# A four-layer graph network: residual adds of the dense sweep moved off the matrix engine to ScalarE, VectorE and adding DMAs

## The chip, the cores and the metric

The kernel runs on one core of one Trainium2 chip. The metric is the device time of one execution in microseconds (us); lower is better.

## What is computed

There are 50000 nodes with 128 features each and 12500 edges (fp32). Four layers follow each other, each with a pre-norm and a residual:

```
h = relu(layernorm(x));  x = x + attention(h, edges)
h = relu(layernorm(x));  x = x + (h + mlp([h, segment_sum(edge_mlp(h))]))
h = relu(layernorm(x));  x = x + gamma*layernorm(mlp(h + unit(weighted_sum(h, edges)))) + beta
h = relu(layernorm(x));  x = x + [h, segment_mean(h, edges)] @ W_out.T + b_out
```

An edge only adds to its target's row, so most nodes get no message.

## The kernel before

**First part, the sparse work.** The edges are gathered, 4 x 128 at a time, in five passes (attention scores, then one pass for each layer's messages). Each pass ends in an indirect adding DMA from GpSimd (`scatter`, L549, issue at L555) into a table in DRAM: `sum_attention` (S0), `sum_edge_mlp` (S1), `sum_weighted` (S2), `sum_mean` (S3). This part is untouched.

**Second part, the dense sweep.** It runs once over all nodes, in NG = 98 groups of 512 nodes: 128 partitions x U = 4 nodes each, 128 features, so a tile of one group is 128 x 512 fp32, 256 KB. For each group it computes all four layers from x and the four tables. Every engine has a function for one slot (`act_slot`, `pe_slot`, `dve_slot`, `sp_slot`), and `slots` (L376) issues them for s = 0, 1, 2 ...: a straight start, a hardware loop of 8 slots a turn, a straight end. In slot s an engine works on group s - lag at each stage: lag 0 for the first two layers, LB = 2 and LB + 1 for the third layer's input and hidden product, LC = 4 for its norm, LD = 5 for the fourth layer's input, LF = 6 for the output. The order inside a slot is the order of the code. All waits are semaphores; the constants in `D_COUNTS` (L326) are how many buffers each tile has.

What belongs to one group, with the lines that the text speaks of:

- SP: `fetch` (L472) loads x, S0, S1 and S2 (four DMAs); S3 is loaded at L494; `store` (L476, L481) writes the finished `o` to the output.
- VectorE: `attend` (L1410, L1412) adds x and S0 to x1. `bn` (L1407) and L1445 take the statistics of 16 tiles of 128 features for four norms at once, and L1449 to L1453 make variances of them (`var`). L1463 adds beta. L1467 to L1471 make scale and shift (`rs`). L1476 is the first norm, x1 -> xn1. L1481 adds the third layer's scaled product to x1 (`x3`). L1493 adds the weighted message to h2 (`comb`). L1502 joins the product in PSUM bank 7 with the mean message to the output `o` (`osb`).
- ScalarE: squares of S2's rows (L762), the root (L606), the norms of the third and fourth layer (L779), and the copies and ReLUs from PSUM (L600, L603).
- TensorE: transposes (L1000), the products with the weights (L1012, L811, L1026, L1041, L1050), a bias of three bf16 rows (L814, L1037), and adds by a product with the identity: L1010 adds x1, the last residual, into bank 7; L1024 adds h1, transposed back, into bank 2; L1052 adds S1's rows.

The two identity products that the change touches are these:

```
pe.matmul(pb[:, 7, :], ident[:, :], B("x1", n), start=False, stop=False, skip_group_check=True)
pe.matmul(bank(2)[:, u, :], B("hT1", n)[:, u, :], ident[:, :], start=False, stop=False,
```

Where the trace names a tile by its place, `rows_src` is x1, s2 or s3, `rows_dst` and `rows_val` the other tiles of the sweep.

## Time and profile before

| | |
|---|---|
| time, median of 3 runs | 3000.63 us (2997.26 to 3002.98) |
| the profiled execution's own time | 2984.57 us |
| its span | 2982.8 us |
| busy over the span | PE 78%, weight loads 50%, VectorE 72%, ScalarE 47%, GpSimd 42% |
| first instruction of the dense sweep | at 1837.95 us of the span |
| granted TensorE clock, mean | 0.897 |

The profile gives each engine's busy time as a share of the span, and this kernel has two stages with different limits, so such shares say little; the stretch of the dense sweep has to be read by itself. TensorE's busy time and its weight loads (PEld) overlap. "Issue" is idle time of an engine for which the profile shows no other cause.

### The profile page before, as it was taken

The page shows a single profiled execution, that of the slowest core. Times are in us where ns is not written, and L with a number is a line of the kernel's source. Part 1 is how long each engine was busy: PE and PEld are TensorE (multiplying, and loading weights), DVE is VectorE, ACT ScalarE, POOL GpSimd, SP SyncE. Part 2 cuts the span into 40 slices and gives each one's busy share as a digit, 9 for nine tenths or more (in the row PEclk, how much of TensorE's full clock was granted, in tenths as well). Part 3 has the DMA queues.
Part 4 walks back from the last instruction along what each step waited for, and adds up shares of the span by engine and source line. Part 5 has one row for each costly group of instructions (what it writes and reads, how often), then busy time and mean ns, then how long its engine had stood idle before and what let it go on. Part 6 is the DMA issues. An engine that isn't in the chain of part 4 may idle for free.

```text
span 2982.8 us, 40858 instructions
## 1 busy us (share of the span) xinstructions
PE 2330.2 (78%) x10930; PEld 1504.5 (50%) x10930; DVE 2152.7 (72%) x8542; ACT 1403.6 (47%) x3992; POOL 1247.4 (42%) x1013
## 2 busy tenths in 40 slices
...
GB/s 184 178 194 158 111 90 117 96 75 106 144 150 130 72 53 135 175 158 80 41 46 54 52 51 103 145 132 144 141 138 145 132 145 137 141 142 137 145 134 40
DMA packets 396496, 354.13 MB, mean 119 GB/s; under 512 B 33062, under 2 KB 308249, under 8 KB 396313
## 3 DMA queue, kind: packets, MB, share of 16 engines
...
q14 instruction: 135, 1.11, 0.1%
...
## 4 chain that ended last, share of the span: by engine, by line
PE 41%; POOL 22%; issue 13%; DVE 10%; DMA 9%; ACT 5%; SPq 0%; DVEq 0%; POOLq 0%; ACTq 0%
PE pb L1041 6%; POOL sum_weighted L555 4%; POOL sum_mean L555 4%; PE pb L1000 4%; DMA sum_attention<-area,idxO 3%; POOL sum_attention L555 3%; PE pb L1010 3%; POOL rows_val L525 3%; PE pb L1024 3%; PE pb L811 3%; PE pb L1052 3%; POOL sum_edge_mlp L555 3%; PE pb L1050 3%; POOL rows_dst L525 3%; PE pb L1012 3%
## 5 line engine op out<-in xcount | busy, mean ns | idle before, releaser
L779 ACT ACTIVATE rows_dst<-rows_src,rows_val 128x128 f32<-128x128 f32 x784 | 311.6, 482 | 6.0 <-DVE rows_val L1471 5.9
L603 ACT ACTIVATE area<-pb 128x512 f32<-128x512 f32 (+1 forms) x175 | 88.2, 533 | 403.8 <-DMA sum_attention<-area,idxO 213.9
L1407 DVE BATCH_NORM_STATS2 rows_val<-rows_src 128x6 f32<-128x128 f32 x1176 | 246.2, 278 | 15.2 <-issue 11.8
L1041 PE MATMUL pb<-w,rows_dst 128*128 128x256 f32 x784 | 221.7, 405 | 0.0
L555 POOL DMA_INDIRECT sum_attention<-area,idxO x100 | 158.5, 1585 | 119.9 <-DMA sum_attention<-area,idxO 77.9
L1000 PE MATMUL pb<-ident,rows_dst 128*128 128x128 f32 x1176 | 177.9, 274 | 36.0 <-DVE rows_dst L1476 31.9
L600 ACT ACTIVATE rows_dst<-pb 128x512 f32<-128x512 f32 x196 | 115.1, 587 | 171.0 <-PE pb L1000 171.0
L814 PE MATMUL pb<-bias_parts,ones 3*128 3x512 bf16 x246 | 97.8, 398 | 123.7 <-ACT hTA L600 114.6
L555 POOL DMA_INDIRECT sum_mean<-area,idxO x100 | 160.2, 1602 | 56.0 <-issue 27.7
L606 ACT ACTIVATE sd<-mv,eps 128x4 f32<-128x4 f32 (+1 forms) x125 | 37.1, 297 | 311.2 <-DVE mv L1078 311.1
L555 POOL DMA_INDIRECT sum_edge_mlp<-area,idxO x100 | 164.3, 1643 | 42.9 <-issue 28.6
L555 POOL DMA_INDIRECT sum_weighted<-area,idxO x100 | 159.5, 1595 | 45.7 <-issue 30.8
L1000 PEld LDWEIGHTS pb<-ident,rows_dst 128*128 128x128 f32 x1176 | 140.4, 141 | 48.9 <-DVE rows_dst L1476 34.6
L1024 PE MATMUL pb<-ident,rows_dst 128*128 128x128 f32 x784 | 161.6, 288 | 0.0
L1041 PEld LDWEIGHTS pb<-w,rows_dst 128*128 128x128 f32 x784 | 133.0, 189 | 54.5 <-issue 44.4
L806 PE MATMUL pb<-ident,wA 128*128 128x128 f32 x400 | 70.3, 305 | 114.0 <-ACT wB L613 47.2
L1026 PE MATMUL pb<-wn,rows_dst 128*128 128x128 f32 x784 | 151.6, 275 | 0.0
L1269 DVE TENSOR_SCALAR sel<-keys_all,keyD 128x512 f32<-128x512 uint16 x300 | 132.3, 502 | 22.9 <-PE pb L956 22.8
L814 PEld LDWEIGHTS pb<-bias_parts,ones 3*128 3x128 bf16 x246 | 22.3, 91 | 228.9 <-ACT hTA L600 120.7
L1024 PEld LDWEIGHTS pb<-ident,rows_dst 128*128 128x128 f32 x784 | 118.6, 191 | 22.2 <-issue 22.2
L1493 DVE SCALAR_TENSOR_TENSOR rows_dst<-rows_src,rows_val,rows_dst 128x128 f32<-128x128 f32 x392 | 111.6, 347 | 23.8 <-ACT rows_dst L779 22.8
L1052 PEld LDWEIGHTS pb<-ident,rows_val 128*128 128x128 f32 x784 | 103.9, 193 | 47.3 <-issue 47.3
...
## 6 DMA issues: line engine op xcount, KB each, us to landing
...
rows_dst<-in_x SPq DMA_DIRECT2D x98, 256.0 KB, 2.6
rows_val<-sum_edge_mlp SPq DMA_DIRECT2D x98, 256.0 KB, 3.6
rows_src<-sum_mean SPq DMA_DIRECT2D x98, 256.0 KB, 4.2
```

The source lines that it names most:

```text
L525: pool.indirect_dma_start(out=buf[:, u, 0:width], out_offset=None, in_=table_ap, in_offset=at(col_of(idx, g, u))).then_inc(ph[name, g % 4] ...
L555: pool.indirect_dma_start(out=table_ap, out_offset=at(col_of(idxO, g, u)), in_=y[g % 2][:, u, 0:width], in_offset=None, compute_op=ALU.add ...
L600: return act.activation(o, i, ACT.Relu, bias=bias)
L779: ins = act.activation(o[:, u, :], i[:, u, :], func, scale=m[:, 2, t:t + 1], bias=m[:, 3, t:t + 1])
L814: pe.matmul(pb[:, b, :], ones16[0:3, :], parts3[:, at_:at_ + C].unsqueeze(1).broadcast_to([3, U, C]), start=True, stop=False, skip_group_c ...
L1000: last = pe.transpose(bank(b)[:, u, :], tiles[:, u, :], ident[:, :])
L1024: pe.matmul(bank(2)[:, u, :], B("hT1", n)[:, u, :], ident[:, :], start=False, stop=False, skip_group_check=True)
L1026: last = pe.matmul(bank(2)[:, u, :], B("u1", n)[:, u, :], wn2[:, :], start=False, stop=True, skip_group_check=True)
L1041: last = pe.matmul(pb[:, 5 + k, 2 * C * u:2 * C * (u + 1)], B("u2", n)[:, 2 * k + u, :], w2[:, :], start=False, stop=True, skip_group_chec ...
L1052: last = pe.matmul(bank(1)[:, u, :], B("s1", n)[:, u, :], ident[:, :], start=False, stop=True, skip_group_check=True)
L1269: ins = ts(sel[:, u, :], kd, col_of(key, g, u), None, ALU.is_equal)
L1407: ins = v.bn_stats(st16[g][:, tile0 + u, :], tiles[:, u, 0:C])
```

## The change

Only the dense sweep changes.

- The last residual is no longer added by TensorE. As soon as x1 holds the first three layers (`x3`), SP stores it to the output (`keep`), and GpSimd later adds `o`, the rest of the fourth layer, to the output in DRAM by an adding DMA.
- x + S0 is no longer computed by VectorE. SP loads x straight into x1, and GpSimd adds S0 to it by an adding DMA; the buffers x and s0 go.
- The first norm with its ReLU is made by ScalarE (`h1`), no longer by VectorE with the ReLU after the transpose.
- h1 is added to x1 by VectorE (`x1h`), no longer by TensorE.
- On ScalarE and TensorE some steps move between slots: the squares from lag 2 to lag 1, u1 from lag 0 to lag 1, and the transpose of h2 and its copy from lag 2 to lag 3. On VectorE `comb` goes from lag 2 to lag 3 and stands between the statistics and the variances; the output (L1502 before) stands ahead of x3.
- `both_products` and `per_tile` are helpers that issue what stood there before, without the identity product.

The core of the diff:

```diff
         assert TURNS > 2
-        D_COUNTS = dict(s2=8, x1=8, s3=8, xn1=2, xn4=2, h2=2, hT1=2, hT2=2, hT4=2, u1=2, u2=2,
-                        o=4, x=4, s0=4, s1=4, squares=1)
+        D_COUNTS = dict(s2=8, x1=8, s3=8, h1=2, xn4=2, h2=2, hT1=2, hT2=2, hT4=2, u1=2, u2=2,
...
+        dn4 = [place(f"dn4_{k}", 2, U) for k in range(2)]
-        dd = phase_sems("d", "x1a var sd rs xn1 t1 h1 hid1 u1 m1 x2 sq norm h2 comb cT cTs hid2 u2 h2p x3 "
+        dd = phase_sems("d", "var sd rs h1 t1 hT1 hid1 u1 m1 x1h x2 sq norm h2 comb cT cTs hid2 u2 h2p x3 "
+        d_x = [sem(f"rows_in{k}") for k in range(4)]
+        d_sum = [sem(f"rows_sum{k}") for k in range(4)]
+        d_kept = [sem(f"rows_kept{k}") for k in range(4)]
...
-                for name, t in (("x", x), ("s0", S0), ("s1", S1), ("s2", S2)):
-                    sp.dma_start(B(name, n), rows_of(t, base_of(n))).then_inc(d_in[n.residue % 4], 16)
-
-            def store(n):
-                hold(dd["osb"], n.number + 1)
+                if n.from_number(8):
+                    hold(d_kept[n.residue % 4], n.quarter * 16 - 16)
+                    hold(dd["xn4"], n.number - 7)
+                if n.from_number(4):
+                    hold(d_sum[n.residue % 4], n.quarter * 16)
+                sp.dma_start(B("x1", n), rows_of(x, base_of(n))).then_inc(d_x[n.residue % 4], 16)
+                if n.from_number(4):
+                    hold(dd["hid1"], n.number - 3)
+                sp.dma_start(B("s1", n), rows_of(S1, base_of(n))).then_inc(d_in[n.residue % 4], 16)
+                if n.from_number(8):
+                    hold(dd["comb"], n.number - 7)
+                sp.dma_start(B("s2", n), rows_of(S2, base_of(n))).then_inc(d_in[n.residue % 4], 16)
+
+            def keep(n):
+                hold(dd["x3"], n.number + 1)
+                if n.from_number(4):
+                    hold(d_out[n.residue % 4], n.quarter * 16)
                 if isinstance(n.number, int) and n.number == NG - 1:
                     for k in range(4):
                         sp.wait_ge(d_out[k], 16 * len(range(k, NG - 1, 4)))
-                sp.dma_start(rows_of(out, base_of(n)), B("o", n)).then_inc(d_out[n.residue % 4], 16)
+                sp.dma_start(rows_of(out, base_of(n)), B("x1", n)).then_inc(d_kept[n.residue % 4], 16)
 
...
-                    if n.from_number(4):
-                        hold(dd["x1a"], n.number - 3)
-                        hold(dd["hid1"], n.number - 3)
-                    if n.from_number(8):
-                        hold(dd["comb"], n.number - 7)
...
+            def pool_slot(g, now):
+                if (n := g(0)) is not None:
+                    hold(d_x[n.residue % 4], nth(n))
+                    pool.dma_start(B("x1", n), rows_of(S0, rows_at_base(n)), accum_op=ALU.add)\
+                        .then_inc(d_sum[n.residue % 4], 16)
+                if (n := g(PO)) is not None:
+                    hold(d_kept[n.residue % 4], nth(n))
+                    hold(dd["osb"], n.number + 1)
+                    pool.dma_start(rows_of(out, rows_at_base(n)), B("o", n), accum_op=ALU.add)\
+                        .then_inc(d_out[n.residue % 4], 16)
+
+            PO = LF + 2
+            slots(pool, pool_slot, NG - 1 + PO, 2)
...
-                if (n := g(LB)) is not None:
+                if (n := g(1)) is not None:
...
-
+                if (n := g(LB + 1)) is not None:
+                    act.wait_ge(dd["cT"], n.number + 1)
+                    cp(B("hT2", n), bank(3)).then_inc(dd["cTs"], 1)
+                if (n := g(1)) is not None:
+                    act.wait_ge(dd["hid1"], n.number + 1)
+                    relu(B("u1", n), bank(1), bn1c[:, 0:1]).then_inc(dd["u1"], 1)
+                act.wait_ge(dd["rs"], now.number + 1)
+                if (n := g(0)) is not None:
+                    norm(B("h1", n), B("x1", n), 0, ACT.Relu).then_inc(dd["h1"], 1)
                 if (n := g(LB + 1)) is not None:
                     act.wait_ge(dd["hid2"], n.number + 1)
                     relu(B("u2", n), bank(4), b1c[:, 0:1]).then_inc(dd["u2"], 1)
...
-                act.wait_ge(dd["rs"], now.number + 1)
+                if (n := g(LD)) is not None:
+                    norm(B("xn4", n), B("x1", n), 3 * U, ACT.Identity).then_inc(dd["xn4"], 1)
                 if (n := g(LB)) is not None:
                     norm(B("h2", n), B("x1", n), U, ACT.Relu).then_inc(dd["h2"], 1)
-                if (n := g(LD)) is not None:
-                    norm(B("xn4", n), B("x1", n), 3 * U, ACT.Identity).then_inc(dd["xn4"], 1)
                 if (n := g(0)) is not None:
                     act.wait_ge(dd["t1"], n.number + 1)
-                    relu(B("hT1", n), bank(0)).then_inc(dd["h1"], 1)
+                    cp(B("hT1", n), bank(0)).then_inc(dd["hT1"], 1)
                 if (n := g(LD)) is not None:
                     act.wait_ge(dd["t4"], n.number + 1)
                     relu(B("hT4", n), bank(3)).then_inc(dd["h4"], 1)
-                if (n := g(0)) is not None:
-                    act.wait_ge(dd["hid1"], n.number + 1)
-                    relu(B("u1", n), bank(1), bn1c[:, 0:1]).then_inc(dd["u1"], 1)
-                if (n := g(LB)) is not None:
-                    act.wait_ge(dd["cT"], n.number + 1)
-                    cp(B("hT2", n), bank(3)).then_inc(dd["cTs"], 1)
 
...
+                if (n := g(LB + 1)) is not None:
+                    pe.wait_ge(dd["comb"], n.number + 1)
+                    if (nd := g(LD + 1)) is not None:
+                        pe.wait_ge(dd["h4"], nd.number + 1)
+                    tr(3, B("h2", n)).then_inc(dd["cT"], 1)
                 if (n := g(LD + 1)) is not None:
                     pe.wait_ge(dd["h4"], n.number + 1)
                     if n.from_number(1):
                         pe.wait_ge(dd["osb"], n.number)
                     bias_rows(7, b_out3)
-                    pe.matmul(pb[:, 7, :], ident[:, :], B("x1", n), start=False, stop=False, skip_group_check=True)
...
-                    bias_rows(2, b_n2)
-                        pe.matmul(bank(2)[:, u, :], B("hT1", n)[:, u, :], ident[:, :], start=False, stop=False,
...
-                    last.then_inc(dd["m1"], 1)
+                    per_tile(2, B("u1", n), wn2[:, :], b_n2).then_inc(dd["m1"], 1)
                 if (n := g(0)) is not None:
-                    pe.wait_ge(dd["xn1"], n.number + 1)
-                    tr(0, B("xn1", n)).then_inc(dd["t1"], 1)
+                    pe.wait_ge(dd["h1"], n.number + 1)
+                    tr(0, B("h1", n)).then_inc(dd["t1"], 1)
...
+                    both_products(5, B("u2", n)).then_inc(dd["h2p"], 1)
...
-                    pe.wait_ge(dd["h1"], n.number + 1)
+                    pe.wait_ge(dd["hT1"], n.number + 1)
...
-                if (n := g(LB)) is not None:
-                    pe.wait_ge(dd["comb"], n.number + 1)
-                    if (nd := g(LD)) is not None:
-                        pe.wait_ge(dd["h4"], nd.number + 1)
-                    tr(3, B("h2", n)).then_inc(dd["cT"], 1)
...
-            def attend(n):
-                v.wait_ge(d_in[n.residue % 4], loads_due(n))
-                tt(B("x1", n), B("x", n), B("s0", n), ALU.add).then_inc(dd["x1a"], 1)
...
+                if (n := g(LB)) is not None:
+                    v.wait_ge(dd["m1"], n.number + 1)
+                    v.wait_ge(dd["x1h"], n.number + 1)
+                    tt(B("x1", n), bank(2), B("x1", n), ALU.add).then_inc(dd["x2"], 1)
+                if (n := g(0)) is not None:
+                    v.wait_ge(d_sum[n.residue % 4], nth(n))
+                    ins = bn(par, 0, B("x1", n))
+                if (n := g(LB)) is not None:
...
+                if (n := g(LB + 1)) is not None:
+                    v.wait_ge(dd["h2"], n.number + 1)
+                    for u in range(U):
+                        ins = stt(out=B("h2", n)[:, u, :], in0=B("s2", n)[:, u, 0:C], scalar=rr8[:, 2 * n.residue, u:u + 1],
+                                  in1=B("h2", n)[:, u, :], op0=ALU.mult, op1=ALU.add)
+                    ins.then_inc(dd["comb"], 1)
+                v.wait_ge(dd["chain"], now.number * 4 + count)
...
                 if (n := g(LB + 1)) is not None:
                     tt(B("x1", n), B("x1", n), over_rows(beta_b[:, :]), ALU.add)
-                if (n := g(-1)) is not None:
-                    attend(n)
+                if (n := g(1)) is not None:
...
                 v.wait_ge(dd["sd"], now.number + 1)
-                c(v.reciprocal(m[:, 2, :], sd16[par][:, :]))
-                if nb is not None:
-                    v.wait_ge(dd["norm"], nb.number + 1)
-                    tt(dn4[:, 0, :], nr4[nb.residue % 2][:, :], dn4[:, 0, :], ALU.add)
+                ins = v.reciprocal(m[:, 2, :], sd16[par][:, :])
+                if (n := g(LB)) is not None:
+                    v.wait_ge(dd["norm"], n.number + 1)
+                    half_den = dn4[n.residue % 2][:, 0, :]
+                    ins = tt(half_den, nr4[n.residue % 2][:, :], half_den, ALU.add)
+                c(ins)
                 stt(out=m[:, 3, :], in0=m[:, 4, :], scalar=-0.5, in1=m[:, 2, :], op0=ALU.mult, op1=ALU.mult)\
                     .then_inc(dd["rs"], 1)
-                v.wait_ge(dd["rs"], now.number + 1)
-                if n0 is not None:
+                if (n := g(LB)) is not None:
+                    v.reciprocal(rr8[:, 2 * n.residue:2 * n.residue + 2, :], dn4[n.residue % 2][:, :, :])
+                if (n := g(LF)) is not None:
+                    v.wait_ge(dd["o4"], n.number + 1)
+                    v.wait_ge(d_in3[n.residue], n.turn * 16 + 16)
+                    if n.from_number(4):
+                        v.wait_ge(d_out[n.residue % 4], n.quarter * 16)
                     for u in range(U):
+                        ins = stt(out=B("o", n)[:, u, :], in0=B("s3", n)[:, u, :],
+                                  scalar=rr8[:, 2 * n.residue + 1, u:u + 1], in1=bank(7)[:, u, :],
+                                  op0=ALU.mult, op1=ALU.add)
+                    ins.then_inc(dd["osb"], 1)
+                if (n := g(LC)) is not None:
                     for u in range(U):
                     ins.then_inc(dd["x3"], 1)
...
+                if (n := g(0)) is not None:
+                    v.wait_ge(dd["h1"], n.number + 1)
+                    tt(B("x1", n), B("h1", n), B("x1", n), ALU.add).then_inc(dd["x1h"], 1)
+                assert count == 4
```

VectorE, one slot in the middle of the sweep, from the add of beta to `comb`, before:

```order
L1463 TENSOR_TENSOR rows_src<-rows_src,beta_b 128x512
L1412 TENSOR_TENSOR rows_src<-rows_dst,rows_val 128x512 [waits d_in1]
L1467 RECIPROCAL rows_val<-rows_val 128x16 [waits d_sd]
L1470 TENSOR_TENSOR rows_val<-rows_val 128x4 [waits d_norm,d_chain]
L1471 SCALAR_TENSOR_TENSOR rows_val<-rows_val 128x16
L1476 TENSOR_SCALAR rows_dst<-rows_src,rows_val 128x128 [waits d_rs]
L1476 TENSOR_SCALAR rows_dst<-rows_src,rows_val 128x128 x3
L1481 SCALAR_TENSOR_TENSOR rows_src<-pb,rows_val,rows_src 128x128 x4
L1487 RECIPROCAL rows_val<-rows_val 128x8
L1493 SCALAR_TENSOR_TENSOR rows_dst<-rows_src,rows_val,rows_dst 128x128 [waits d_h2,d_chain]
L1493 SCALAR_TENSOR_TENSOR rows_dst<-rows_src,rows_val,rows_dst 128x128 x3
```

The same stretch of the slot now, to the first add of the next slot (`comb` stands ahead of it, between the statistics and the variances):

```order
L1482 TENSOR_TENSOR rows_src<-rows_src,beta_b 128x512
L1486 TENSOR_SCALAR rows_val<-rows_src 128x4 [waits d_in3]
L1488 TENSOR_SCALAR rows_val<-rows_src 128x4
L1490 RECIPROCAL rows_val<-rows_val 128x16 [waits d_sd]
L1494 TENSOR_TENSOR rows_val<-rows_val 128x4 [waits d_norm]
L1496 SCALAR_TENSOR_TENSOR rows_val<-rows_val 128x16 [waits d_chain]
L1499 RECIPROCAL rows_val<-rows_val 128x8
L1506 SCALAR_TENSOR_TENSOR rows_dst<-rows_src,rows_val,pb 128x128 [waits d_out2,d_in36,d_o4]
L1506 SCALAR_TENSOR_TENSOR rows_dst<-rows_src,rows_val,pb 128x128 x3
L1512 SCALAR_TENSOR_TENSOR rows_src<-pb,rows_val,rows_src 128x128 x4
L1518 TENSOR_TENSOR rows_src<-rows_dst,rows_src 128x512 [waits d_h1]
L1448 TENSOR_TENSOR rows_src<-pb,rows_src 128x512 [waits d_x1h,d_m1]
```

The full-tile add with its wait for the loads (L1412) and the norm (L1476, 4 instructions) are gone, and a full-tile add with a wait for `h1` (L1518) stands at the end of the slot.

ScalarE, one slot from the root to the next root's squares, before:

```order
L606 ACTIVATE rows_val<-rows_val,eps 128x16 [waits d_var]
L600 ACTIVATE rows_dst<-pb,b1c 128x512 [waits d_hid2]
L779 ACTIVATE rows_dst<-rows_src,rows_val 128x128 [waits d_rs]
L779 ACTIVATE rows_dst<-rows_src,rows_val 128x128 x7
L600 ACTIVATE rows_dst<-pb 128x512 [waits d_t1]
L600 ACTIVATE rows_dst<-pb 128x512 [waits d_t4]
L600 ACTIVATE rows_dst<-pb,bn1c 128x512 [waits d_hid1]
L603 ACTIVATE rows_dst<-pb 128x512 [waits d_cT]
L762 ACTIVATE rows_val<-rows_src 128x128 [waits d_in3]
L762 ACTIVATE rows_val<-rows_src 128x128 x3
```

Now:

```order
L636 ACTIVATE rows_val<-rows_val,eps 128x16 [waits d_var]
L633 ACTIVATE rows_dst<-pb 128x512 [waits d_cT]
L630 ACTIVATE rows_dst<-pb,bn1c 128x512 [waits d_hid1]
L795 ACTIVATE rows_dst<-rows_src,rows_val 128x128 [waits d_rs]
L795 ACTIVATE rows_dst<-rows_src,rows_val 128x128 x3
L630 ACTIVATE rows_dst<-pb,b1c 128x512 [waits d_hid2]
L795 ACTIVATE rows_dst<-rows_src,rows_val 128x128 x8
L633 ACTIVATE rows_dst<-pb 128x512 [waits d_t1]
L630 ACTIVATE rows_dst<-pb 128x512 [waits d_t4]
L801 ACTIVATE rows_dst,rows_val<-rows_src 128x128 [waits d_in3]
L801 ACTIVATE rows_dst,rows_val<-rows_src 128x128 x3
L805 ACTIVATE rows_val<-rows_val 128x4 [waits d_sq]
```

The norms go from 8 instructions of 128 x 128 to 12, the first 4 of them directly behind the wait for `rs`, and two copies that stood at the end of the slot (`hid1`, `cT`) now stand ahead of that wait.

## Rows read from the trace of the kernel before

**Rows 1.** Stretches of the sweep and of the last scatter-adds: busy us (x instructions), TensorE clock, DMA share.
```profile
2100.00:2900.00 800.00, 795.92 (x4377) 547.15 (x4377) 760.44 (x3255) 536.59 (x1626) 0.00 (x0) 1.00 0.42 140
2900.00:2983.00 83.00, 71.72 (x375) 47.21 (x373) 67.22 (x296) 48.96 (x142) 0.00 (x0) 0.99 0.12 45
1829.00:1838.00 9.00, 0.00 (x0) 0.00 (x0) 0.05 (x1) 0.00 (x0) 6.18 (x4) 0.50 0.33 29
```
**Rows 2.** Groups of instructions by line, 2100 to 2900 us: busy, mean ns | idle before.
```profile
L779 ACT ACTIVATE rows_dst<-rows_src,rows_val 128x128 f32<-128x128 f32 x562 | 223.2, 482 | 4.2 <-DVE rows_val L1471 4.2
L1407 DVE BATCH_NORM_STATS2 rows_val<-rows_src 128x6 f32<-128x128 f32 x852 | 178.2, 278 | 14.2 <-issue 11.8
...
L1024 PE MATMUL pb<-ident,rows_dst 128*128 128x128 f32 x565 | 116.6, 288 | 0.0
...
L1010 PE MATMUL pb<-rows_src,ident 128*128 128x512 f32 x142 | 79.9, 645 | 0.0
...
L1476 DVE TENSOR_SCALAR rows_dst<-rows_src,rows_val 128x128 f32<-128x128 f32 x284 | 79.1, 342 | 2.6
...
L1412 DVE TENSOR_TENSOR rows_src<-rows_dst,rows_val 128x512 f32<-128x512 f32 x54 | 36.9, 684 | 0.0
...
L1412 DVE TENSOR_TENSOR rows_src<-rows_dst 128x512 f32<-128x512 f32 x17 | 11.6, 683 | 0.0
```
**Rows 3.** TensorE in order of time, 2400 to 2412 us: start, us, instruction.
```profile
2400.39 0.39 PE L814 MATMUL pb<-bias_parts,ones 3*128 3x512 bf16 x1
...
2408.51 0.38 PE L814 MATMUL pb<-bias_parts,ones 3*128 3x512 bf16 x1
2408.82 1.12 PE L1010 MATMUL pb<-rows_src,ident 128*128 128x512 f32 x2
2409.79 1.05 PE L1012 MATMUL pb<-wout,rows_dst 128*128 128x128 f32 x8
2410.68 1.02 PE L811 MATMUL pb<-rows_dst,w 128*128 128x512 f32 x2
2411.63 0.39 PE L814 MATMUL pb<-bias_parts,ones 3*128 3x512 bf16 x1
```
**Rows 4.** Who waited for whom, 2100 to 2900 us: total us, times, longest.
```profile
ACT rows_dst L600 <- PE pb L1000: 121.1, 71, 1.8
ACT rows_dst L600 <- PE pb L1052: 82.0, 71, 1.2
...
ACT rows_dst L600 <- PE pb L811: 52.2, 71, 0.8
...
DVE rows_dst L1493 <- ACT rows_dst L779: 13.3, 43, 0.6
DVE rows_val L1407 <- issue: 11.8, 9, 1.4
```
**Rows 5.** DMA issues, 2100 to 2900 us: KB each, median us to landing; the queue's share.
```profile
q1 hardware_dynamic: 61159, 111.65, 41.8%
...
rows_dst<-in_x SPq DMA_DIRECT2D x71, 256.0 KB, 2.6
...
out_x<-rows_dst SPq DMA_DIRECT2D x70, 256.0 KB, 2.0
...
rows_dst<-sum_attention SPq DMA_DIRECT2D x18, 256.0 KB, 2.9
```
**Rows 6.** GpSimd, the last four scatter-adds of 64 KB each.
```profile
1829.14 1.55 POOL L555 DMA_INDIRECT sum_mean<-area,idxO  x1 [2.48 <-DMA sum_mean<-area,idxO]
...
1834.69 1.54 POOL L555 DMA_INDIRECT sum_mean<-area,idxO  x1 [0.30 <-issue]
```
**Rows 7.** VectorE where the sweep begins and ends.
```profile
1837.95 0.24 DVE L1401 MEMSET rows_val<- 128x96 f32 x2 [29.38 <-DMA sum_mean<-area,idxO]
...
1844.39 0.69 DVE L1412 TENSOR_TENSOR rows_src<-rows_dst 128x512 f32<-128x512 f32 x1 [6.17 <-DMA rows_src<-sum_weighted]
...
2979.04 1.12 DVE L1502 SCALAR_TENSOR_TENSOR rows_dst<-rows_src,rows_val,pb 128x128 f32<-128x128 f32 x4 [1.74 <-PE pb L1012]
```

113 lines of the change are left out of this document (38 added, 75 removed).

## The prediction

> **What bounds the kernel now.** Only the dense sweep changes, so I first read the busy time by stretches. Between 2100 and 2900 us TensorE is busy for 795.92 of 800 us at a granted clock of 1.00, VectorE for 760.44, ScalarE for 536.59, GpSimd for nothing [rows 1]. Then the groups by line in the same stretch: a line issued once a slot stands there 71 times (54 + 17 for the add of x and S0) [rows 2]. So a slot takes 800/71 = 11.27 us. The order of time shows it more closely: from one bias row behind L811 to the transposes and back, TensorE's products start directly behind each other [rows 3], and the reader should see that no idle time is written there. The waits say the same from the other side: every large wait in this stretch is ScalarE's for TensorE (121.1 + 82.0 + 52.2 us), while VectorE's own are 13.3 us for ScalarE and 11.8 us of "issue", 9 times, once a turn of the loop [rows 4]. TensorE bounds the sweep, and VectorE is only 5% behind it. So whatever TensorE loses beyond 0.55 us a slot is of use only if VectorE loses too.
>
> **TensorE.** L1010 is removed: it starts at 2408.82 and the next line starts at 2409.79, 0.97 us [rows 3]. L1024 is removed: four products of 128 x 128, which I price by the four of L1012 beside it, 2409.79 to 2410.68, 0.89 us [rows 3]. (By its own group L1024 reads 116.6/71 = 1.64 us [rows 2], but those spans overlap their neighbours, so the start-to-start time is the one to take.) What is moved, the transpose of h2 and the two helpers, issues the same products. TensorE needs 795.92/71 = 11.21 - 0.97 - 0.89 = **9.35 us** a slot.
>
> **VectorE.** The first norm L1476 goes: 79.1/71 = 1.11 us. The add L1412 goes: (36.9 + 11.6)/71 = 0.68 us. An add of the same tile size comes (h1 to x1); I take 0.68 us for it, by the same rows [rows 2]. Everything else is only reordered. VectorE needs 760.44/71 = 10.71 - 1.11 = **9.60 us** a slot. Of its idle time of 0.56 us a slot, the wait of L1493 for ScalarE (13.3/71 = 0.19 us) should go, since `comb` now takes an h2 of the slot before. The loop's branch (11.8/71 = 0.17 us) stays. The rest, 0.2 us of short waits inside its own chain, goes in part because `comb` now fills the wait behind the statistics: I keep 0.08 us. That gives **9.85 us**.
>
> **ScalarE.** Four more instructions like L779, at 223.2/568 = 0.39 us each (8 in a slot, 71 slots; the trace shows 562 of them) [rows 2]: 536.59/71 = 7.56 + 1.57 = **9.13 us** a slot. It has waited 3.60 us a slot for TensorE [rows 4], so 0.7 us of slack remains. The moves of hid1 and cT to the next slot, ahead of the wait for `rs`, put products there that have long been ready. New is the ring var, root, rs, h1, transpose, copy, product: the add x1h waits for h1, but with the output and x3 (2 x 4 instructions of some 0.26 us, 2 us) ahead of it, and h1's four norms take 1.6 us.
>
> **DMA and GpSimd.** SP issues five transfers a slot (x, S1, S2, S3, keep) where it issued six. GpSimd issues two adding ones. Plain transfers of 256 KB cost the 16 engines 0.418 x 800 / (6 x 71) = 0.785 us each [rows 5]. An adding transfer of a whole tile does not occur before, and I bound it. From below: no dearer than a plain one, 0.785 us of the engines, and nothing for GpSimd. From above: four scatter-adds of 64 KB, which carry the same 256 KB. They keep the engines busy for 0.33 x 9 = 2.97 us and GpSimd for 6.18 us [rows 1], and from the first issue to the last landing they take 1837.95 - 1829.14 = 8.8 us [rows 6, 7]. They are 512 pieces of 512 B where the new one is 128 of 2 KB, like one scatter-add in number of rows; so I take the issue of one, 1.55 us, and about 1.6 us of the engines. Then GpSimd is busy for 3.1 us and the engines for 5 x 0.785 + 2 x 1.6 = 7.1 us of a slot of 9.85. From above it would be 12.4 and 9.9 us: both are rivals below.
>
> Latency is covered. SP's load of group n + 1 stands in its queue behind `keep` of group n - 6, which waits for the x3 that VectorE makes near the end of slot n - 2; the sum is needed at the start of slot n + 1, two slots or 19.7 us later. In that time lie the load (2.6 us [rows 5]) and the adding transfer, 8.8 us at the upper bound: 11.4 us. If that cover were gone, every microsecond over 19.7 would be divided over the three slots that this ring spans. On GpSimd the output's add of group n - 8 stands behind the wait for x of group n; it waits for nothing else that is late, and VectorE needs its buffer only two slots later. A load is queued behind `keep`, which also waits for the output's add of four groups earlier.
>
> The Trainium skill, DMA: Bandwidth & Descriptors, section "Anatomy of one DMA", fits a GpSimd transfer as 2.0 us plus its bytes over 436 GB/s. As an estimate that is 2.6 us for 256 KB, where the upper bound from the rows is 8.8 us; both lie under the cover, so the sum comes out the same.
>
> **The sum.** 98 slots x (11.24 - 9.85) us = 136 us, with 11.24 us as the slot between the loop's turns (2411.63 less 2400.39, the same instruction) [rows 3]. Less: the first slot now waits for x and then for the sum. VectorE began 1844.39 - 1837.95 = 6.4 us behind the last scatter-add [rows 7]; I add 4 us. The end now has an adding transfer where a store landed in 2.0 us [rows 5]: 2 us. The net is **-130 us**, so 2984.57 - 130 = 2854.6 us for the profiled execution. That execution lies 16 us under the median of the three runs, 3000.63 us; against the median the forecast is **2870 us**.
>
> **Rivals.**
>
> 1. *TensorE was not the wall; VectorE with its fixed waits was.* VectorE's 95% speaks for it. Then the slot is 9.60 + 0.56 = 10.16 us, the gain 98 x 1.08 - 6 = 100 us: 2900 us. Against it stand the starts without gaps [rows 3] and ScalarE's 3.6 us of waits for TensorE [rows 4]. The Trainium skill, Perfetto Trace Analysis, section "Identifying the Most-Contended Engine", calls matmul busy time a poor measure of headroom and asks for the weight loads' share; that is 547.15 of 800 us, 68% [rows 1], and by it this rival would be the case. Chance 0.12.
> 2. *ScalarE becomes late.* It has one queue of 23 instructions a slot with waits on both other engines. If 1.3 us of waits stay beside its 9.13 us, the slot is 10.4 us: 98 x 0.84 - 6 = 76 us, 2925 us. For it speaks that h1 now passes through ScalarE twice and TensorE once between two slots; against it the 3.6 us that it idles now. Chance 0.12.
> 3. *The adding transfers load the DMA engines.* At the upper bound, 9.9 us of a slot of 9.85, loads come late and the slot becomes some 10.9 us: 98 x 0.34 - 6 = 27 us, 2973 us. Chance 0.06.
> 4. *GpSimd becomes the bound (slower).* If an adding transfer is issued in pieces of 512 B like the scatter-adds, each takes GpSimd 6.2 us and two take 12.4 us a slot; it decides from 5.6 us each on. Then the slot is 12.4 us: 98 x 1.16 + 6 = +120 us, 3120 us. For it: every adding transfer in this trace moves 512 B pieces, at 1.55 us for 128 rows. Against: the rows of the new one are 2 KB and lie together. Chance 0.07.
> 5. *A colder TensorE* is no rival of its own: in the last 83 us it is busy for 71.72 us, 86%, and still has a clock of 0.99 [rows 1]; it will be busy for 95%.
>
> **How the numbers follow.** My forecast, 9.85 us a slot, has 0.63; its own bounds are a VectorE without any wait beyond the branch (9.6 to 9.7 us, -154 us, 2846 us) and one that keeps 0.4 us of them (10.0 us, -115 us, 2886 us). The range takes in rivals 1 and 2: 2842 to 2926 us, which leaves out 0.13 and what I have not thought of. 0.2%, 6 us, is about what a measurement of this kernel can tell from no change. Faster by more than that are the forecast, rivals 1 to 3: 0.63 + 0.12 + 0.12 + 0.05 = 0.92, with 0.01 of rival 3 near no change; slower is rival 4, 0.07; 0.01 is left for the same.
>
> **What would show it.** In the profile after: VectorE at 97% and more of a slot of 9.8 to 9.9 us, TensorE at 95% with short waits for VectorE, ScalarE at 93%, L1010 and L1024 gone, DMA share near 0.7, no wait of VectorE for the sum. Wrong would be: a slot over 10.1 us; ScalarE without gaps (rival 2); a wait for a DMA ahead of the first statistics (rival 3); GpSimd's two issues filling the slot (rival 4). If VectorE's instructions next to GpSimd's issues are longer than before, 0.28 us for one of L1407 [rows 2], the price of GpSimd's work is on VectorE and I have not counted it.

## The result, and the profile after

The changed kernel takes 2886.23 us (median of 4 runs, 2881.02 to 2898.14), the kernel before 2998.95 us (4 runs, 2994.07 to 3002.98): a ratio of 0.963, 95% interval 0.9597 to 0.9664. The forecast was 2870 us with a range of 2842 to 2926. The profiled execution is the slowest of the four, 2898.14 us with a span of 2896.6.

The sweep is what the change touches. It begins at 1857.7 us, with the memset ahead of the first slot, and lasts to the end of the span: 1038.9 us, against 2982.8 - 1837.95 = 1144.9 us before, **106 us less**. The phases ahead of it are the same code; in this execution they took 20 us more. In the twelve profiles of the experiments the sweep begins between 1845 and 1862 us. The comparisons below are therefore made on the sweep, each measured from its first memset. They are good to about 2 us: the second slot takes 8.2 us in some profiles (here, `turn16`, `dve_straight`) and 6.2 to 6.5 us in others (`noloop`, the three with a part undone), for a reason that the runs do not show.

Busy time by stretches, as in [rows 1]. The columns are TensorE, its weight loads, VectorE, ScalarE and GpSimd (busy us, instructions), the granted clock, the DMA share and GB/s. The first stretch answers to the first of [rows 1], the second, four slots, lies within one turn of the loop:

```profile
2100.00:2800.00 700.00, 683.54 (x3615) 458.47 (x3615) 652.06 (x2912) 625.61 (x1874) 120.86 (x139) 0.99 0.72 182
2455.00:2494.00 39.00, 38.95 (x210) 26.29 (x210) 37.48 (x169) 36.14 (x110) 6.97 (x8) 1.00 0.74 190
```

The second row shows the new regular slot. TensorE has no gap in 39 us; VectorE is at 96%, ScalarE at 93%, the DMA engines at 0.74, GpSimd at 18%. From one `x2` add to the next (L1448) it is 9.67 us, where my forecast had 9.68 and the branch's share. The first row is not like this: 139 issues of GpSimd are 69.5 slots, 10.07 us each. What the turns of the loop do is in the waits of the same 700 us, which answer to [rows 4] (columns: who waited, at which line, for whom: us in total, times, longest):

```profile
ACT rows_val L636 <- DVE rows_val L1478: 43.9, 69, 2.7
ACT rows_dst L630 <- PE pb L1031: 23.1, 69, 1.3
DVE rows_dst L1506 <- PE pb L1047: 22.8, 70, 1.6
PE pb L1031 <- DVE rows_dst L1470: 15.8, 8, 2.3
DVE rows_src L1448 <- issue: 15.4, 8, 2.3
```

and in the order of time on TensorE: first the regular slot, from one transpose of h2 to the next (L1074's products are its last), and below it a turn. Both answer to [rows 3].

```profile
2462.71 0.66 PE L1031 MATMUL pb<-ident,rows_dst 128*128 128x128 f32 x4
2463.30 0.39 PE L845 MATMUL pb<-bias_parts,ones 3*128 3x512 bf16 x1
2463.61 1.16 PE L1047 MATMUL pb<-wout,rows_dst 128*128 128x128 f32 x8
2464.61 1.02 PE L842 MATMUL pb<-rows_dst,w 128*128 128x512 f32 x2
2465.57 0.38 PE L845 MATMUL pb<-bias_parts,ones 3*128 3x512 bf16 x1
2465.88 1.16 PE L853 MATMUL pb<-wn,rows_dst 128*128 128x128 f32 x8
2466.88 0.60 PE L1031 MATMUL pb<-ident,rows_dst 128*128 128x128 f32 x4
2467.41 0.39 PE L997 MATMUL pb<-bias_parts,ones 3*128 3x512 bf16 x1
...
2470.07 0.60 PE L1031 MATMUL pb<-ident,rows_dst 128*128 128x128 f32 x4
2470.57 1.12 PE L1072 MATMUL pb<-rows_dst,wn 128*128 128x512 f32 x2
2471.53 1.05 PE L1074 MATMUL pb<-ident,rows_dst 128*128 128x128 f32 x8
```

```profile
2419.42 1.05 PE L1074 MATMUL pb<-ident,rows_dst 128*128 128x128 f32 x8
2422.43 0.65 PE L1031 MATMUL pb<-ident,rows_dst 128*128 128x128 f32 x4 [1.95 <-DVE rows_dst L1470]
2423.01 0.39 PE L845 MATMUL pb<-bias_parts,ones 3*128 3x512 bf16 x1
2423.32 2.07 PE L1047 MATMUL pb<-wout,rows_dst 128*128 128x128 f32 x8
2425.19 1.80 PE L842 MATMUL pb<-rows_dst,w 128*128 128x512 f32 x2
2426.92 0.38 PE L845 MATMUL pb<-bias_parts,ones 3*128 3x512 bf16 x1
```

At the turn TensorE stands for 1.95 us, because VectorE's `comb` is late, and then L1047 takes 2.07 us where it takes 1.16, and L842 1.80 where it takes 1.02. Those are products at the lower of the two clocks, 1.2 instead of 2.4 GHz, which was granted for 3.4 us. Stretches around two turns show it as a granted clock of 0.87, the mean over 13 us:

```profile
2422.00:2435.00 13.00, 12.57 (x61) 8.52 (x62) 11.21 (x53) 9.79 (x30) 2.27 (x3) 0.87 0.56 142
2503.00:2516.00 13.00, 12.45 (x60) 8.06 (x61) 11.28 (x52) 9.73 (x29) 2.61 (x3) 0.87 0.57 143
```

VectorE's own record at the same turn says why `comb` is late:

```profile
2414.34 0.60 DVE L1512 SCALAR_TENSOR_TENSOR rows_src<-pb,rows_val,rows_src 128x128 f32<-128x128 f32 x2
2414.85 0.68 DVE L1518 TENSOR_TENSOR rows_src<-rows_dst,rows_src 128x512 f32<-128x512 f32 x1
2417.45 0.69 DVE L1448 TENSOR_TENSOR rows_src<-pb,rows_src 128x512 f32<-128x512 f32 x1 [1.91 <-issue]
```

Behind the last instruction of a turn (L1518, the add x1h) it waits for nothing that the profile shows, and still starts the first of the next turn 1.91 us later. Finally the DMA queues in the 700 us, which answer to [rows 5] (share of the 16 engines; then the median from issue to landing):

```profile
q1 hardware_dynamic: 49680, 90.74, 38.0%
q0 software_dynamic: 19987, 36.39, 34.1%
q14 instruction: 42, 0.34, 0.2%
...
out_x<-rows_dst POOLq DMA_DIRECT2D x70, 256.0 KB, 4.4
...
rows_src<-sum_attention POOLq DMA_DIRECT2D x69, 256.0 KB, 4.0
```

The two adding transfers land in 4.4 and 4.0 us. 139 of them take 34.1% of 700 us: 1.72 us of the engines each. No wait of VectorE for a sum is in the list of waits. VectorE's own instructions are not longer beside GpSimd's issues: one of the statistics takes 0.28 us on average, in this kernel as before, and in experiment 7 0.279 us while GpSimd issues and 0.277 us while it does not.

### The profile page after: what moved, and what is told of

It reads as the page before. It is cut to its first block, busy times and chain, and to the rows that moved or that the text cites. A ratio compares the mean times of both kernels' runs of the same rounds, so it can differ in the third digit from the quotient of the medians.

```text
span 2896.6 us, 39787 instructions
## 1 busy us (share of the span) xinstructions
PE 2218.2 (77%) x9950; PEld 1406.5 (49%) x9950; DVE 2019.9 (70%) x8151; ACT 1543.6 (53%) x4384; POOL 1415.2 (49%) x1209
## 4 chain that ended last, share of the span: by engine, by line
PE 39%; POOL 21%; issue 13%; DVE 12%; DMA 9%; ACT 5%; POOLq 0%; DVEq 0%; SPq 0%; ACTq 0%
PE pb L1001 7%; PE pb L1031 4%; POOL sum_weighted L568 4%; PE pb L1047 4%; PE pb L853 4%; DMA sum_attention<-area,idxO 3%; POOL sum_mean L568 3%; POOL sum_attention L568 3%; POOL rows_val L538 3%; PE pb L842 3%; POOL rows_dst L538 3%; POOL sum_edge_mlp L568 3%; PE pb L1072 3%; PE pb L1074 2%; PE pb L901 2%
## 5 line engine op out<-in xcount | busy, mean ns | idle before, releaser
L795 ACT ACTIVATE rows_dst<-rows_src,rows_val 128x128 f32<-128x128 f32 x1176 | 472.6, 487 | 1.6 <-DVE rows_val L1496 1.6
L616 POOL DMA_DIRECT2D rows_src<-sum_attention x98 | 84.9, 866 | 536.4 <-DMA rows_src<-in_x 517.6
L621 POOL DMA_DIRECT2D out_x<-rows_dst x98 | 85.6, 874 | 326.8 <-DVE rows_dst L1506 313.1
L1425 DVE BATCH_NORM_STATS2 rows_val<-rows_src 128x6 f32<-128x128 f32 x1176 | 236.5, 277 | 11.0 <-DMA rows_src<-sum_attention 10.8
L1031 PE MATMUL pb<-ident,rows_dst 128*128 128x128 f32 x1176 | 183.8, 280 | 67.3 <-ACT rows_dst L795 44.9
L1031 PEld LDWEIGHTS pb<-ident,rows_dst 128*128 128x128 f32 x1176 | 137.8, 142 | 87.8 <-ACT rows_dst L795 45.8
L633 ACT ACTIVATE rows_dst<-pb 128x512 f32<-128x512 f32 x221 | 128.9, 583 | 31.1 <-PE pb L853 27.9
L1506 DVE SCALAR_TENSOR_TENSOR rows_dst<-rows_src,rows_val,pb 128x128 f32<-128x128 f32 x392 | 110.0, 343 | 33.4 <-PE pb L1047 33.4
L1074 PEld LDWEIGHTS pb<-ident,rows_dst 128*128 128x128 f32 x784 | 104.8, 195 | 47.9 <-issue 47.9
L643 ACT ACTIVATE wA<-rows_src,mv 128x128 f32<-128x128 f32 x200 | 82.4, 482 | 77.3 <-DVE mv L1101 77.3
```

Source lines behind the costliest of these rows:

```text
L633: return act.activation(o, i, ACT.Copy)
L795: ins = act.activation(o[:, u, :], i[:, u, :], func, scale=m[:, 2, t:t + 1], bias=m[:, 3, t:t + 1])
L1031: last = pe.transpose(bank(b)[:, u, :], tiles[:, u, :], ident[:, :])
L1074: last = pe.matmul(bank(1)[:, u, :], B("s1", n)[:, u, :], ident[:, :], start=False, stop=True, skip_group_check=True)
L1425: ins = v.bn_stats(st16[g][:, tile0 + u, :], tiles[:, u, 0:C])
```

## The experiments

The open questions: what a turn of the loop costs and through what; and which engine sets the 9.67 us, since a slot as forecast is no proof that VectorE sets it. T1 says that a turn costs 3.7 us by VectorE's stall, TensorE's gap and its lower clock; T2 that the turn adds only VectorE's stall and the rest is contention.

**1. Turns: 16 slots in one, and none.**

```diff
-            with engine.Fori(first, TURNS) as i:
-                for j in range(R):
+            with engine.Fori(1, TURNS // 2) as pair:
+                i = pair * 2
+                for j in range(2 * R):
```

(`noloop` has `for s in range(last + 1)` over the straight slots in its place.)

> The changed kernel with 16 slots in one turn of the hardware loop in place of 8, on all engines (5 turns in place of 10 on VectorE). Theory T1 (a turn stalls VectorE by 1.8 to 2.3 us, TensorE then has no product for 1.9 us, its granted clock falls for 3.4 us, and the whole costs 3.7 us): 5 turns x 3.7 us less, 18 us less than the changed kernel's 2886 us, 2868 us, and in its profile the stretches at half clock number half as many. Rival T2 (a turn costs only the stall of VectorE beyond what it cost before, some 0.5 to 1 us; the rest of the slot's 10.14 us is contention of the DMA engines or of GpSimd, that has nothing to do with turns): 2 to 5 us less, 2882 us, and the clock falls elsewhere.

> The changed kernel with all its slots written out, no hardware loop. T1: 10 turns x 3.7 us less, 37 us less, 2849 us, slots of 9.67 us without a break and a clock of 1.00 throughout the sweep. T2: 5 to 10 us less, 2878 us, with slots of 10.0 us and more in the mean. Third possibility: fetching straight code costs what the turn did, spread over the slots; then 2886 us or more, with 'issue' idle time of the engines everywhere.

Measured: `noloop` 2861.61 us, ratio 0.9534 to before (0.9518 to 0.9549), its sweep 1003.3 us, 36 us less than the change's; every slot from the eleventh on takes 9.67 us. T1 wanted 37. (In time it is 25 us less; the phases ahead of the sweep differ by some us from run to run.) But `turn16` has 2890.93 us (0.9635, 0.9614 to 0.9656) and a sweep of 1033.0 us, only 6 us less where T1 wanted 18. From the starts of the `x2` add, a turn of 8 slots takes 80.78 us in the mean, 3.4 us more than 8 x 9.67. So a jump costs 3.4 us in the changed kernel (9 jumps, 31 us of the 36) and, worked out in the same way, 6.0 us in `turn16` (4 jumps, 24 us). The waits of `turn16` say what is new, and its queue of instructions:

```profile
ACT rows_dst L802 <- issue: 19.2, 8, 3.5
PE pb L1032 <- DVE rows_dst L1471: 11.3, 4, 3.3
DVE rows_src L1449 <- issue: 10.1, 4, 2.8
```

```profile
q14 instruction: 80, 0.66, 0.3%
```

Now ScalarE stands as well, twice in a turn for up to 3.5 us, and the instruction queue has moved 80 packets of 8 KB in 700 us, where the changed kernel moved 42. The Trainium skill, Runtime: NRT & Kernel Launch, section "Instruction fetch mechanics", says that a taken branch whose target is no longer in the sequencer's small window of pages has to fetch it first, and that kernels prefer full unrolling where they can have it. The trace agrees: with 8 slots in a turn ScalarE has no stall, with 16 it has, and without a loop neither has one, though the queue moves 52 such packets in 700 us of `noloop`.

**2. Whose jump is it?** VectorE's slots alone written out; the others keep their loop of 8.

```diff
-            slots(v, dve_slot, NG - 1 + LF, 2)
+            for s in range(NG + LF):
+                dve_slot(straight(s), Group(s, s % R, s // 4, s // R))
```

> The changed kernel with VectorE's slots alone written out; TensorE, ScalarE, SP and GpSimd keep their loop of 8 slots. With every slot written out on every engine the sweep was 36 us shorter. T1 (it is VectorE's jump back, and its 1.8 to 2.3 us of 'issue', that costs; the other engines' jumps are hidden): the same 35 us less in the sweep, about 2860 us. T3 (each engine's jump costs; VectorE's is only the one that shows): a part of it stays, slots at the turn of 10 us and more behind another engine's 'issue', 2870 to 2880 us.

Measured: 2857.41 us, 0.953 (0.9508 to 0.9551), sweep 1007.1 us. It is VectorE's jump: at the turns of the other engines its slot is 9.75 us instead of 9.67, 0.08 us more. In time this version cannot be told from `noloop` (0.9534).

```profile
2100.00:2800.00 700.00, 700.00 (x3763) 472.20 (x3761) 677.63 (x3035) 650.78 (x1953) 124.41 (x143) 1.00 0.77 187
```

**3. The clock's share.** Products for TensorE's gap, in the first slot of each turn:

```diff
             def pe_slot(g, now):
+                if now.residue == 0 and not isinstance(now.number, int):
+                    for k in range(2):
+                        stationary(0, w1[:, :], B("hT1", g(1)))
```

> The changed kernel with two products of w1 and an old hT1 (512 columns each, some 0.85 to 1.0 us each at full clock) into bank 0, which nobody reads, on TensorE ahead of its wait for comb, in the first slot of each turn alone. They fill its 1.9 us without work. T1, clock part: if the fall of the clock costs 1.4 us or more of the 3.7 us, the time is 10 x 1.4 = 14 us less, 2872 us, and the granted clock stays at 1.00. If the fall of the clock is only a companion of the stall (T2), the products cost nothing or a little: 2886 to 2890 us.

Measured: 2885.44 us, 0.9625 (0.9602 to 0.9648), no change in the time that can be told; in the sweep 1033.7 us, 5 us less. The clock did stay at 1.00, and TensorE's wait for `comb`, 15.8 us, has shrunk to 1.5 us, but VectorE's `issue` of 15.5 us in 8 turns stands:

```profile
2100.00:2800.00 700.00, 696.67 (x3683) 463.18 (x3683) 657.99 (x2950) 631.98 (x1896) 121.71 (x140) 1.00 0.75 185
```

My 14 us were too much because the clock does not fall in every turn. In the changed kernel it fell at six of the nine turns, for 3.4 us each; TensorE's gap was 1.86 to 2.33 us there and 1.86 to 2.01 us at the other three. Turns with the fall take 81.2 us, those without 79.9. So the clock costs 1.3 us in six turns, 8 us of the sweep, and the stall the rest, 2.5 us at each jump. `warm` agrees: its nine turns are 7 us shorter together. The sweep shows only 5 us, because the added products also stand in the slots 8 and 16, where VectorE does not jump yet; there they cost 3.2 us.

**4. The control on the kernel before**, the same edit as `turn16`:

> The kernel before with 16 slots in a turn. Its TensorE never waited for VectorE at a turn: T1 expects at most 5 x 0.6 = 3 us less than 2999 us, the same within the measurement. If turns cost 3.7 us whatever bounds the slot: 18 us less, 2981 us.

Measured: 3010.39 us, 1.0033 (1.0019 to 1.0048), slower than before, where both readings had it the same or faster; sweep 1154.1 us, 9 us more. Its turns get the same new stalls (ScalarE 9.5 us of `issue` in 4 turns, and TensorE itself 10.3 us in 4), and a stall of TensorE is not covered by anything there.

**5. One part undone at a time.** `undo_sum`: S0 into its own buffer and added by VectorE. `undo_out`: the last residual on TensorE and a plain store of o. `undo_both`: the two edits together.

```diff
undo_sum
+                sp.dma_start(B("s0", n), rows_of(S0, base_of(n))).then_inc(d_x[n.residue % 4], 16)
-                    pool.dma_start(B("x1", n), rows_of(S0, rows_at_base(n)), accum_op=ALU.add)
+                tt(B("x1", n), B("x1", n), B("s0", n), ALU.add).then_inc(dd["x1a"], 1)
undo_out
+                    pe.matmul(pb[:, 7, :], ident[:, :], B("x1", n), start=False, stop=False, skip_group_check=True)
-                sp.dma_start(rows_of(out, base_of(n)), B("x1", n)).then_inc(d_kept[n.residue % 4], 16)
-                    pool.dma_start(rows_of(out, rows_at_base(n)), B("o", n), accum_op=ALU.add)
+                sp.dma_start(rows_of(out, base_of(n)), B("o", n)).then_inc(d_out[n.residue % 4], 16)
```

> One part undone: S0 is loaded by SP into a buffer of its own and VectorE adds it to x, at the place that this add had before (between the variance and the root). GpSimd's adding transfer into x1 is gone. VectorE has 0.68 us more a slot. VectorE the wall of the slot (my forecast): 98 x 0.6 to 0.68 = 59 to 67 us more than the changed kernel, 2945 to 2953 us. TensorE the wall at 9.67 with VectorE 0.37 us below it: 98 x 0.31 = 30 us more, 2916 us. If the adding transfer costs something of its own (shared port, contention), its removal gives it back and the price is smaller than either.

> The other part undone: the last residual goes back to TensorE as a product with the identity (512 columns, 0.97 us), o is stored plainly by SP, and neither x3 is stored nor added by GpSimd. TensorE gets 9.35 + 0.97 = 10.32 us a slot. My forecast (VectorE bounds, TensorE has 0.32 us of slack): the slot becomes 10.32 us, 98 x 0.65 = 64 us more, 2950 us. TensorE already the wall at 9.67: 98 x 0.97 = 95 us more, 2981 us. Turns then cost less, as before: up to 20 us less than either.

> Both adding transfers undone: S0 added by VectorE, the last residual a product on TensorE, o stored plainly; only the other order of the work, and h1's norm on ScalarE with x1h on VectorE, stay. TensorE the wall (10.53 us in undo_out): the same 10.53 us, since VectorE's 9.30 + 0.68 = 9.98 us lie under it, 2955 to 2962 us, or a few us less by cheaper turns (DMA share 0.45). If VectorE bounded undo_out in part: 10.8 us and more, 2985 us.

| run | us, median | ratio to before (95%) | sweep us | regular slot us |
|---|---|---|---|---|
| changed kernel | 2886.23 | 0.963 (0.9597 to 0.9664) | 1038.9 | 9.67 |
| `undo_sum` | 2902.13 | 0.9678 (0.9656 to 0.97) | 1049.7 | 9.94 |
| `undo_out` | 2961.79 | 0.9866 (0.984 to 0.9892) | 1108.9 | 10.53 |
| `undo_both` | 2974.29 | 0.9916 (0.9895 to 0.9937) | 1119.5 | 10.53 |

```profile
2450.00:2500.00 50.00, 48.94 (x264) 32.69 (x263) 49.48 (x218) 45.20 (x136) 4.32 (x5) 1.00 0.65 183
```

The row is of `undo_sum`. With 0.68 us more on VectorE the slot grows by 0.27 us only, and now VectorE is the one with the fewest gaps (49.48 of 50 us busy). So in the changed kernel VectorE had some 0.4 us of room. (98 x 0.27 would be 26 us of sweep, and it is 11, since the turns are 7 us cheaper together, the first `x2` add comes 6 us earlier, without the wait for an adding transfer, and the second slot is 2 us shorter.) With the one product back on TensorE it grows by 0.86 us, and adding VectorE's 0.68 us to that changes nothing in the slot. The forecast for `undo_out` from "VectorE bounds" was 10.32 us; TensorE as the wall said 10.64. It is TensorE that sets the 9.67 us, and the product is worth 0.86 us, not 0.97. What `undo_both` has over `undo_out`, 11 us of sweep, is in its turns: a jump costs 4.8 us against 3.1, 15 us in nine, and its first `x2` add comes 6 us earlier. Its time is 12 us above the range that I expected. Of the 106 us of the change, 70 are lost again without the adding of `o` in DRAM, 11 without that of S0, and 81 without both; 25 stay for the move of h1 and the new order.

**6. TensorE relieved further.** Two bias rows left out, on top of `dve_straight`, so the output lacks two biases; the first of the four output products then starts its bank (`start=True`):

```diff
-                    bias_rows(7, b_out3)
...
-                    per_tile(2, B("u1", n), wn2[:, :], b_n2).then_inc(dd["m1"], 1)
+                    per_tile(2, B("u1", n), wn2[:, :]).then_inc(dd["m1"], 1)
```

> VectorE's slots written out as in dve_straight; the bias rows of the banks 7 and 2 (b_out and b_n2, one product of 512 columns each, 0.31 us from start to start) are left out, so the output lacks these two biases. TensorE has 0.62 us less a slot. If TensorE is the wall of the 9.67 us (as undo_sum and undo_out say), the slot falls until VectorE's 9.30 us of busy time stop it: 9.3 to 9.4 us, 98 x 0.3 = 29 us less than dve_straight's 2857 us, 2828 us. If VectorE or a ring of waits holds it at 9.67 (my forecast): 9.6 to 9.67 us, 2850 to 2857 us.

Measured: 2832.86 us, 0.9435 (0.9416 to 0.9453), a slot of 9.38 us. My stated forecast here, that VectorE or a ring holds the slot at 9.67, was wrong, and the wall that `undo_sum` pointed to is confirmed from the other side. Now VectorE has hardly any room, and ScalarE little:

```profile
2450.00:2500.00 50.00, 47.81 (x266) 34.19 (x265) 49.48 (x226) 47.68 (x148) 8.74 (x10) 1.00 0.83 204
```

**7. Room of the DMA engines and of GpSimd.**

```diff
-                    pool.dma_start(rows_of(out, rows_at_base(n)), B("o", n), accum_op=ALU.add)
+                    for table in (out, S3):
+                        pool.dma_start(rows_of(table, rows_at_base(n)), B("o", n), accum_op=ALU.add)
```

> The changed kernel with one more adding transfer a slot on GpSimd's queue: o is added to the rows of S3 of the same group as well, which nobody reads again. DMA share 0.73 + 1.72/9.67 = 0.91 in the sweep, GpSimd 27% busy. If the adding transfers are covered (my forecast): 0 to 5 us more than 2886 us. If the DMA engines or GpSimd's writes of descriptors are near their bound (rival 3 or a shared port with VectorE): VectorE's instructions get longer or loads come late, 20 us and more.

```profile
2100.00:2800.00 700.00, 676.29 (x3572) 454.78 (x3571) 643.47 (x2881) 617.80 (x1854) 180.67 (x206) 0.98 0.88 206
```

```profile
PE pb L1032 <- DVE rows_dst L1471: 23.1, 8, 4.1
DVE rows_src L1449 <- issue: 22.7, 8, 4.0
```

Measured: 2901.2 us, 0.9683 (0.9654 to 0.9712), sweep 1051.6 us, 13 us more, where I expected 0 to 5 in time and have 15. The regular slot is still 9.67 us at a DMA share of 0.88: the adding transfers are covered, and GpSimd's work does not touch VectorE's. The 13 us are in the turns, where a jump costs 4.8 us: VectorE's stall is 22.7 us in 8 of them, 2.8 us each in place of 1.9, and TensorE's wait for `comb` grows with it.

**8. Does the stall grow with the load of the DMA engines?** Four more plain stores a group in the kernel before:

```diff
+                if not isinstance(n.number, int):
+                    for table in (S0, S1, S2[:, 0:C], S3):
+                        sp.dma_start(rows_of(table, base_of(n)), hTA[:, :, :]).then_inc(d_extra, 16)
```

> The kernel before, with four more plain stores a group in the loop's slots, of an unused tile of 256 KB to rows of S0 to S3 that nobody reads again. DMA share 0.42 + 4 x 0.785 / 11.24 = 0.70. If VectorE's stall at the jump grows with the DMA engines' load (its instructions come in packets of 8 KB over the same 16 engines; 1.31 us at 0.42, 1.62 at 0.56, 1.92 at 0.73, 2.88 at 0.88 so far): about 1.9 us in place of 1.31, and, since TensorE's queue covers it there, 0 to 10 us more than 2999 us. If the stall grew for another reason (GpSimd's descriptors, the adding transfers, the new order): 1.3 us as before.

```profile
2100.00:2800.00 700.00, 696.79 (x3837) 479.33 (x3835) 665.24 (x2843) 469.35 (x1418) 0.00 (x0) 1.00 0.72 232
```

```profile
DVE rows_val L1413 <- issue: 9.7, 8, 1.3
```

Measured: 2996.23 us, 0.9983 (0.9971 to 0.9994). At 0.72 the stall is 9.7/8 = 1.2 us, no more than before. The load by itself does not set it; and `undo_both`, at 0.46, has one of 16.5/7 = 2.4 us. So I read, at the turns, the packet of the instruction queue and VectorE's instructions on either side of it. In the changed kernel (2415.3 to 2415.5 us) and in the one before (2369.6 to 2370.0 us):

```profile
DMA  0000000000000000000000000000090000000000
...
q14 instruction: 1, 0.01, 11.9%
```

```profile
DMA  0000000000000000000000090000000000000000
...
q14 instruction: 1, 0.01, 7.7%
```

```profile
2369.46 1.12 DVE L1502 SCALAR_TENSOR_TENSOR rows_dst<-rows_src,rows_val,pb 128x128 f32<-128x128 f32 x4
2371.85 0.87 DVE L1407 BATCH_NORM_STATS2 rows_val<-rows_src 128x6 f32<-128x128 f32 x4 [1.27 <-issue]
```

The row of 40 digits is the window in 40 slices, so the packet starts at 2415.45 us in the one and at 2369.83 in the other. The first instruction of the next turn starts at 2417.45 and 2371.85: 2.0 us after the packet in both. At the 80 jumps of the ten profiles in which VectorE has a loop, the distance is 1.88 to 2.14 us in 77, and 2.26 to 2.52 in three whose packet took 0.84 to 1.08 us. What differs is what VectorE still had to do when the packet started. Before, the turn ended in the four instructions of the output, 1.12 us that wait for nothing new, and 0.75 us of them lay behind the packet. Now it ends in x1h, which waits for h1, and 0.08 us are left. In `undo_both` VectorE had stood for 0.1 to 0.5 us when the packet came, and in `double_add` for over 1 us at five of nine jumps (stalls of 3.1 to 4.0 us, with the packet still 2.0 us ahead of the first instruction). Read so, the stall is 2.0 us less the work that is left, or plus the time until the packet. Why the packet is so late under a second adding transfer, and not under four plain stores, stays open. The part on the head start is a reading of the traces: a version whose turn ends in instructions that wait for nothing was not tried.

**9. The end at half the clock.** On top of `dve_straight`, products that nobody reads in the slots behind the last group:

```diff
+                tail = isinstance(now.number, int) and now.number >= NG
+                if tail:
+                    warm(1 if now.number < NG + 2 else 3)
```

> dve_straight with products into bank 0 that nobody reads (512 columns of w1 and an old hT1), on TensorE in the slots behind the last group alone, where it idles. The end of the sweep runs at half the clock for 34 us of its last 42 to 50. If that half clock is a part of the end's cost: L1047 takes 1.0 in place of 1.8 to 2.1 us, L842 0.96 in place of 1.9, 5 us less in all, and a clock of 1.00 to the last product. If the end is held by waits alone: nothing, or 1 to 3 us more by the added products.

Measured: 2859.0 us, 0.9527 (0.9503 to 0.9551), sweep 1007.3 us against 1007.1. The clock stayed at 1.00 until 2841 us, when it fell for 3.4 us, and the products of L1047 took 1.16 us each time, where four of five had taken 1.65 to 2.08. Nothing came of it in the sum. But the products that were added are in the way as well: from the last but one `x2` add to the end it is 59.8 us against 57.3, which only the second slot hides (6.4 us against 8.2). So the run shows that this remedy does not pay, and not what the half clock costs there; that stays open.

## Why the time came out near the forecast, and which steps missed

**TensorE: mis-sized, 9.35 against 9.67 us, and with it the wall.** It is TensorE that bounds the slot, and VectorE does not [experiments 5, 6]; the sign that I gave, TensorE at 95% with short waits for VectorE, did not come. L1024 gave the 0.89 us: bank 2's products took 1.89 us from start to start before, and take 1.00 now (2465.88 to 2466.88). Before:

```profile
2400.71 0.49 PE L1024 MATMUL pb<-ident,rows_dst 128*128 128x128 f32 x2
...
2402.60 0.60 PE L1000 MATMUL pb<-ident,rows_dst 128*128 128x128 f32 x4
```

L1010 gave 0.86, not 0.97: the four output products took 0.89 us behind another product of their kind [rows 3], and take 1.00 behind a bias row (2463.61 to 2464.61). The rest is 0.2 us in two places of the new order: the three groups of transposes take 1.62 us from start to start where they took 1.50, and hid1's product 0.96 where it took 0.86.

**VectorE: taken as the wall, and it isn't.** I forecast 9.60 us of work; it is 37.48/39.0 x 9.67 = 9.29 us inside a turn and 652.06/69.5 = 9.38 in the mean. "Everything else is only reordered" was the step that missed. Counted up to the start of the next instruction, four that were there before cost less in the new order: the `x2` add 0.60 us in place of 0.67, the statistics of bank 4 0.79 in place of 0.87, the reciprocal of the roots 0.16 in place of 0.25, the shift 0.09 in place of 0.17. That is 0.3 us a slot: the next instruction now starts before they end. My 9.68 us without the branch agreed with the 9.67 us by luck, because TensorE was taken 0.32 us too short and VectorE up to 0.3 us too long. Rival 1, in which VectorE keeps all its waits, is excluded too: in the regular slot it has 0.2 us for L1047 left.

The Trainium skill, Perfetto Trace Analysis, section "Identifying the Most-Contended Engine", asks to judge TensorE's headroom by its rate of operations and the share of its weight loads. The latter is 26.29/39 = 67% in a slot in which TensorE is nevertheless the wall; the measurement decides, and by it busy time without a gap was here the better sign.

**The branch: "stays, 0.17 us a slot" was wrong.** The stall grew from 1.3 to 1.9 us, and, more than that, lost its cover. Before, with VectorE 0.5 us a slot under TensorE, TensorE had no gap at the jumps, and the 8 slots of a turn took 0.7 us more than 8 x 11.24. Now the stall passes through to TensorE as a gap of 1.95 us, and a jump costs 3.4 us. Nine jumps are 31 us where I had 17. That VectorE has less slack is not enough to explain it: in `undo_out` VectorE is 1.1 us a slot under TensorE (602.11 us busy in 64 slots, 9.4 of 10.53 us), and still TensorE has gaps of 1.4 to 1.9 us at the jumps, which cost 3.1 us each. What the two share, and the kernel before has not, is above all that `comb` stands at the head of TensorE's slot. No version moved `comb` alone, so this cause is argued and not shown.

**"A colder TensorE is no rival": wrong.** I took its mean clock of 0.99 at 86% busy time in the last 83 us as safe. In the regular slots it is never idle now, and yet at six of nine turns the clock fell behind one gap of 1.9 to 2.3 us. The price is small, 8 us.

**ScalarE, DMA and GpSimd: right or near.** ScalarE 625.61/69.5 = 9.00 us, forecast 9.13. An adding transfer 1.72 us of the engines, forecast 1.6 between bounds of 0.785 and 2.97; its issue on GpSimd 0.87 us (120.86/139), forecast 1.55 with 6.2 above. Rival 4 is excluded by these issues: one for the whole 256 KB, and GpSimd busy for 17% of the time. Rival 3 is excluded by `double_add`. The estimate of 2.6 us from the Trainium skill's page DMA: Bandwidth & Descriptors, section "Anatomy of one DMA", is under the 4.0 and 4.4 us to landing that this trace shows beside five other transfers; the cover of 19.7 us held both.

**Start: right. End: 15 us, not 2.** The first `x2` add is 24.4 us behind the memset, before 20.2: the 4 us. From the start of the last `x2` add to the end it is 49.6 us, before 34.7. 6 of the 15 us are the adding transfer: L1506 ends at 2887.9, the last adding transfer is issued at 2888.7, behind the landing of x1's store, and the span ends at 2896.6, 8.7 us behind L1506; before, the end was 2.6 us behind L1502 [rows 7]. The other 9 us lie in the last four slots, which take 10 us each though there is less in them; in `dve_straight` TensorE stands in them for `comb` (1.6 us) and for ScalarE's copies (0.7 to 0.8 us).

The sum, all in the profiled execution: 97 regular slots 1.57 us shorter are -152 us; turns and first slots +27; start +4; end +15: -106 us. The forecast was -136, +4, +2, -130 in all. So the sweep gained 24 us less than forecast, and the two largest misses, the turns and the end, are partly made up by a slot of 9.67 us where I had 9.85 with its branch. That is luck, not foresight.
